# First attention: both heads' column scores issued together, ahead of the row scores

## What was changed

In each step the column scores of head 0 and head 1 are issued one behind the other, and the row scores of the step 24 places ahead follow them; they stood between the two. Nothing else changes: the same instructions, the same waits, the same buffers.

```diff
                 for n in range(STEPS):
                     scores_t(n, 0)
+                    scores_t(n, 1)
                     if n + LEAD < STEPS:
                         scores(n + LEAD)
-                    scores_t(n, 1)
                     if n % NU in WEIGH_AT:
```

## The computation

```python
q, k, v = jnp.split(qkv, 3, axis=-1)                       # 16 heads, HD = 8
scores = jnp.einsum('bhqd,bhkd->bhqk', q, k) / float(HD) ** 0.5
scores = jnp.where(causal, scores, -10000.0)
attn = jax.nn.softmax(scores, axis=-1)
o = jnp.einsum('bhqk,bhkd->bhqd', attn, v)
```

## Baseline

| | before |
|---|---|
| time, median of 3 runs | 1120.9 us (1119.98 to 1124.02) |
| the profiled execution: time, span | 1120.39 us, 1118.4 us |
| PE (matmuls) busy in the span | 954.7 us (85%) |
| DVE busy | 669.1 us (60%) |
| ACT busy | 598.1 us (53%) |
| mean granted clock of TensorE, share of full speed | 0.924 |

### One profiled run, no edit

The page is one execution under the profiler, slowest core; times in us unless marked ns, Lnnn a source line. Parts: engine busy times, 40 slices in busy tenths (PEclk is TensorE's granted clock), DMA queues, the critical chain, the costliest instruction groups (busy, mean ns, idle before and its releaser), DMA issues. The chain is left out here.

```text
span 1118.4 us, 19872 instructions
## 1 busy us (share of the span) xinstructions
PE 954.7 (85%) x6747; PEld 495.0 (44%) x6747; DVE 669.1 (60%) x1334; ACT 598.1 (53%) x1271; POOL 372.5 (33%) x858
## 2 busy tenths in 40 slices
PE   0274489999999999998499957959899899998997
PEld 0152133333333333332133345747677666665664
DVE  8853779999999999992333483161544333332354
ACT  1365068888888888888355524422554433332222
POOL 3433224434443443443433621540460000002731
PEclk9896579999999999999699978976999999998999
DMA  8156812112112111000630000007010011111111
GB/s 208 19 153 210 261 45 61 44 49 56 44 49 54 45 45 52 22 14 19 183 76 0 1 1 1 1 1 255 31 45 1 18 31 42 42 44 33 52 49 35
DMA packets 83218, 66.90 MB, mean 60 GB/s; under 512 B 27312, under 2 KB 61744, under 8 KB 83120
## 3 DMA queue, kind: packets, MB, share of 16 engines
q1 hardware_dynamic: 75936, 58.81, 18.8%
q0 software_dynamic: 2048, 4.20, 1.2%
q10 hardware_dynamic: 5136, 2.62, 0.8%
HBM read 38.07 MB, written 27.53 MB: 59 GB/s over the span
## 5 line engine op out<-in xcount | busy, mean ns | idle before, releaser
L561 DVE TENSOR_REDUCE nmax<-ps 128x2 f32<-128x1024 f32 (+3 forms) x384 | 351.3, 952 | 38.3 <-PE ps L623 28.2
L598 ACT ACTIVATE probs<-ps 128x512 f32<-128x512 f32 (+3 forms) x768 | 316.2, 501 | 92.7 <-PE ps L635 92.3
L635 PE MATMUL ps<-q,k 51*128 51x512 bf16 (+3 forms) x768 | 203.9, 332 | 7.7 <-DMA q<-shift_dram 3.7
L615 PE MATMUL ps<-k,q 48*128 48x512 bf16 (+3 forms) x768 | 169.2, 342 | 23.9 <-POOL shift L519 14.0
L652 PE MATMUL ps<-probs,v_all 128*18 128x512 f32 (+3 forms) x1536 | 175.9, 494 | 0.3 <-POOL probs L548 0.3
L635 PEld LDWEIGHTS ps<-q,k 51*128 51x128 bf16 x768 | 64.2, 93 | 186.4 <-ACT probs L598 175.7
L547 POOL TENSOR_TENSOR idle<-zero 128x1 f32<-128x1 f32 x256 | 49.6, 194 | 221.6 <-ACT probs L598 221.1
L548 POOL TENSOR_SCALAR_AFFINE_SELECT probs<-probs 128x256 f32<-128x256 f32 x256 | 104.3, 407 | 0.0
L1441 POOL DMA_INDIRECT yr<-sorted_y,place x32 | 30.7, 961 | 201.5 <-POOLq L1318 192.0
L623 PE MATMUL ps<-mask,ident 64*128 64x64 bf16 (+1 forms) x1024 | 86.1, 208 | 0.0
L1351 PE MATMUL ps<-W,b_xT 128*128 x160 | 78.0, 611 | 0.0
(11 more groups left out here) (233 smaller groups left out, 1552.1 us busy)
## 6 DMA issues: line engine op xcount, KB each, us to landing
split<-part SPq DMA_DIRECT2D x48, 256.0 KB, 3.8
q<-split SPq DMA_DIRECT2D x64, 96.0 KB, 2.5
k<-split SPq DMA_DIRECT2D x64, 96.0 KB, 2.5
W<-in_L_ffn_W_dram SPq DMA_DIRECT2D x24, 256.0 KB, 5.6
o<-ev SPq DMA_DIRECT2D x128, 36.0 KB
sorted_x<-empty ACTq DMA_DIRECT2D x1, 2560.0 KB, 11.7
xb<-sorted_x SPq DMA_DIRECT2D x40, 64.0 KB, 1.9
sorted_y<-b_y SPq DMA_DIRECT2D x40, 64.0 KB, 1.5
```

The lines of the kernel that those rows point to most:

```text
L561: v.tensor_reduce(out, k.ps[:, 2 * (n % 2):2 * (n % 2) + 2, 0:w], AX.X, ALU.max, negate=True).then_inc(maxed, 1)
L598: act.activation(probs[:, e % RING, 0:w], k.ps[:, 4 + e % 3, 0:w], ACT.Exp, scale=float(HD) ** -0.5).then_inc(exped, 1)
L615: mm = pe.matmul(out[h][:, 0:w], Q[p % SLOTS][rows, t * P:(t + 1) * P], K[p % SLOTS][rows, c0:c0 + w], start=True, stop=True)
L635: pe.matmul(k.ps[:, 4 + (2 * n + h) % 3, 0:w], K[p % SLOTS][rows, t * P:(t + 1) * P], Q[p % SLOTS][rows, q0:q0 + w], start=True, stop=True ...
```

## A guess before measuring

The prediction saw no engine alone at its limit and a PE-ACT loop through a freed bank as the bound. 4 x 0.26 x 32 pairs gave 33 us, two thirds kept as 22 us of loss: 1143 us, range 1114 to 1162.

## Measured

Run time went up by 3.1%.

The change made the kernel slower: 1156.0 us (1151.96 to 1158.97) against 1120.4 us (four executions each), a ratio of 1.0308 with a 95% interval of 1.0265 to 1.0352, so 36 us. The spans of the two profiled executions differ by 37.8 us (1156.2 and 1118.4 us), and the mean granted clock is the same (0.925 and 0.924).

A forecast was written before the change was run, and what follows sets the result against it.

The forecast's parts named there:

- a round: Loop between PE and ACT in the steady stretch: no engine alone at its limit; product, next column scores and ACT's start shift together.
- The sum: Added time over the stage: 4 x 0.26 x 32 pairs gives 33 us, of which two thirds, 22 us, are kept.
- The price of one place: Row scores moved behind the waiting column score, ahead of the product: a shift of up to 0.26 us.
- the number of places: Products of a pair with row scores newly ahead of them: most of the six, counted as four.
- the part given back: Row scores that waited for DVE anyway (36.7 us) and better column-score overlap return a part; two thirds of 33 us kept.
- Better overlap of the paired column scores: On PE, the two column scores overlap better when paired, giving back part of the 33 us; no separate size.
- The prediction's way to a faster kernel: PE's work sets pace; pairing saves some 0.1 us in each of 192 products, about 1102 us; chance of faster 0.16.

## Looking back

### Why the prediction was right in direction and mechanism, and low in size

The main cause: in the old order row scores ran on PE while the last column score ahead of a product waited for its PSUM bank. PE takes its matmuls in program order, so in the new order it waits for the bank first and does the row scores behind that column score, ahead of the product. This pushed back five of a pair's six products by 0.20 to 0.30 us; a pair of heads grew from 12.12 to 13.29 us, and the kernel from 1120.4 to 1156.0 us. PE's idle time ahead of column scores rose from 2.8 to 31.1 us, of which some 11 us, in a step without a product, cost nothing as far as the runs show: with the new order in the steps without a product alone, PE had the same 0.35 us of idle time in that step of each pair, and the stretch around it took 4.69 us as in the old order.

With all exponentials cut to half, which frees the banks earlier, the new order took 1130.1 us and the old one 1112.3 us, so half of the distance of 36 us went. With all maxima cut to half it stayed: 1153.7 and 1117.4 us.

- What bounds the kernel: the prediction named a round (column score, exponential, freed bank, column score, product, next column score) although DVE and PE looked fuller than ACT, and forecast a slower kernel. Right: from the first column score to the one that waits for its bank it took 0.91 us in both kernels. The sign that told it was ACT idle ahead of each group of exponentials, waiting for PE, while PE's column score waited for ACT.
- PE in program order: the changed kernel's column score starts at 306.41 us after 0.22 us idle, and the row scores, which don't need that bank, at 306.42. The Trainium skill, page "TensorE: Matmul & The Clock Gate", section "Step-by-step: what each phase is for", says that only weight loads are pulled ahead and that the matmuls "stay in program order"; the trace agrees with the matmuls' part, by that 0.22 us.
- The size was the step that failed. The sum took 0.26 us at four of a pair's six products and gave a third of it back: 0.69 us a pair, 22 us. The price of one place was near; the number of places was one too low, and the part given back too large. The way from the waiting column score to its product, by the weight loads of the two traces, grew at five products: by 0.30, 0.20, 0.30, 0.20 and 0.22 us, in the steps 8, 10, 0, 2 and 5, 1.22 us together. The product of step 6 came 1.53 us after the one ahead of it, 1.52 us before the change: its column score did not wait for a bank. The pair grew by 1.17 us, 37 us for 32 pairs: five places instead of four, and almost nothing given back.
- The part given back did not come: row scores do wait less for maxima by their weight loads (16.2 us instead of 36.7), but PE's matmuls idled for maxima for 9.5 us before and 9.3 us after, so it freed nothing. Better overlap of the paired column scores did not show either: PE's busy time for a pair is 12.09 us before (59.86 of 60 us, times 12.12) and 12.30 us after (55.55 of 60, times 13.29). So 0.96 of the 1.17 us are idle time and 0.21 longer busy time.
- The prediction's way to a faster kernel (PE's own work sets the pace, and pairing the column scores saves 0.1 us at each product) did not come about: PE's busy time did not shrink, and its idle time grew.
- DVE, at 92% in the old kernel, was no limit worth naming: halving its maxima took 0.3% off the old order.
- Two further orders bound the explanation. With the product issued ahead of the row scores the kernel took 1164.0 us, so row scores behind the waiting column score do harm on either side of the product: from that column score to the next ones it took 1.41 us there, 1.40 in the change and 1.20 in the old order. Only those between the column score that starts the round and the one that waits for the bank run beside it; the old order has two blocks of them there, the new one has one. With the new order only in the six steps without a product the kernel took 1130.4 us. A pair grew by 0.37 us there, all of it in one stretch, where row scores waited 0.28 us for a maximum ahead of a product.

Open is the distance of 18 us between the two orders that remains with halved exponentials. A pair is 0.67 us longer there in the new order, and PE is busy 0.39 us longer in it for the same matmuls; worse overlap of the two heads on PE is not excluded as the reason.

### What to carry to other kernels

When an engine works in program order and a step waits for a buffer that another engine frees, the work that needs no such buffer belongs ahead of that step, if the round through this wait sets the pace; work put behind it was added to the round here, on whichever side of the product it landed. To find the pace, follow one round in the timeline from start to start and add up its gaps, since busy shares of 92% and 99.8% here belonged to engines that did not set it alone. Idle time is no price either, unless the round gets longer by it. A shorter wait in the table of waits is a gain only if nothing else was being waited for at the same time.

### Unexpected in the hardware's rows

Weight loads name waits that cost nothing: in the kernel before, those of the column scores show 175.7 us of waiting for ACT over the stage, while the matmuls behind them show 2.8 us. The load at 304.12 us has 0.85 us of it, which is the time under the product that was running. Only the matmul rows told how much of PE was empty, and only the distance from product to product how much of that was lost.
